# Looked-up rows on 128 partitions, written from two halves; stacked high parts in PSUM

## The edit

The gathered rows now lie field after field over 128 partitions, in 10 gathers for each tile instead of 11 on 117 partitions. `gathered` has two halves for even and odd tiles, which are written to HBM directly, by three transfers for each tile; the write stands at the head of SyncE's turn. The copy to `leaving` is gone. The lookup of a tile may begin when the half's last tile is written. Of a stacked unit ScalarE makes two copies: the upper rows' high part goes to a PSUM bank, and VectorE subtracts it from there; the lower rows' goes to `stacked`.

```diff
...
+SLOTS = -(-FIELDS * SAMPLES // P)
+FULL = FIELDS * SAMPLES // SLOTS
...
-        ids_sb = sb("ids_sb", [GP, TILES * SLOTS], I32)
-        offsets_sb = sb("offsets_sb", [GP, SLOTS], I32)
-        rows_sb = sb("rows_sb", [GP, SLOTS], I32)
-        gathered = sb("gathered", [GP, SLOTS * DIM])
-        leaving = sb("leaving", [GP, SLOTS * DIM])
+        ids_sb = sb("ids_sb", [P, TILES * SLOTS], I32)
+        offsets_sb = sb("offsets_sb", [P, SLOTS], I32)
+        rows_sb = sb("rows_sb", [P, 2, SLOTS], I32)
+        gathered = sb("gathered", [P, 2, SLOTS * DIM])
...
+        stacked_ps, stacked_ps_end = ps[HALF:P, 7, :], ps[HALF:P, 0, :]
...
-            def look_up(t):
-                nc.gpsimd.tensor_tensor(rows_sb[:], ids_sb[:, bass.ds(t * SLOTS, SLOTS)], offsets_sb[:],
+            def look_up(tile, half):
+                nc.gpsimd.tensor_tensor(rows_sb[:, half, :], ids_sb[:, bass.ds(tile * SLOTS, SLOTS)], offsets_sb[:],
                                         ALU.add).then_inc(rows_ready, 1)
-                pool.wait_ge(rows_ready, t + 1)
-                pool.sem_inc(rows_seen, 1)
-            def gather(first, end):
+            def gather(tile, half, first, end):
+                if first == 0:
+                    pool.wait_ge(rows_ready, tile + 1)
+                    pool.sem_inc(rows_seen, 1)
                 for j in range(first, end):
                     nc.gpsimd.indirect_dma_start(
-                        gathered[:, DIM * j:DIM * (j + 1)], None, table[:, :],
-                        bass.IndirectOffsetOnAxis(ap=rows_sb[:, j:j + 1], axis=0),
-                    ).then_inc(tile_gathered, 16)
+                        gathered[:, half, DIM * j:DIM * (j + 1)], None, table[:, :],
+                        bass.IndirectOffsetOnAxis(ap=rows_sb[:, half, j:j + 1], axis=0),
+                    ).then_inc(tile_gathered[half], 16)
+            def rows_free(tile, half):
+                pool.wait_ge(x0_written[half], 8 * WRITES * (tile - half))
+            EARLY, MIDWAY = 7, 9
             pool.wait_ge(ids_loaded, 32)
-            look_up(0)
-            gather(0, SLOTS)
-            pool.wait_ge(leaving_ready, 1)
-            look_up(1)
-            gather(0, SLOTS)
+            for tile in range(2):
+                look_up(tile, tile)
+                gather(tile, tile, 0, SLOTS)
+            rows_free(2, 0)
+            look_up(2, 0)
             low_parts(START, "1b")
-            pool.wait_ge(leaving_ready, 2)
-            look_up(2)
-            gather(0, 2)
+            gather(2, 0, 0, SLOTS)
+            rows_free(3, 1)
+            look_up(3, 1)
             low_parts(START, "1d")
-            gather(2, SLOTS)
-            with pool.Fori(0, TILES - 3) as t:
+            gather(3, 1, 0, EARLY)
+            def turn(t, half):
                 low_parts(t, "2b")
-                pool.wait_ge(leaving_ready, t + 3)
-                look_up(t + 3)
-                gather(0, 1)
+                gather(t + 3, 1 - half, EARLY, MIDWAY)
                 low_parts(t, "2d")
                 low_parts(t, "1b")
-                gather(1, 3)
+                gather(t + 3, 1 - half, MIDWAY, SLOTS)
+                rows_free(t + 4, half)
+                look_up(t + 4, half)
                 low_parts(t, "1d")
-                gather(3, SLOTS)
+                gather(t + 4, half, 0, EARLY)
+            with pool.Fori(0, TILES - 5, 2) as t:
+                for half in range(2):
+                    turn(t + half, half)
+            with pool.Fori(TILES - 4, TILES - 3) as t:
+                low_parts(t, "2b")
+                gather(t + 3, 1, EARLY, MIDWAY)
+                low_parts(t, "2d")
+                low_parts(t, "1b")
+                gather(t + 3, 1, MIDWAY, SLOTS)
+                low_parts(t, "1d")
             with pool.Fori(TILES - 3, TILES - 1) as t:
                 for unit in POOL_LOWS[1]:
...
-            def write_x0(tile):
-                sp.wait_ge(leaving_ready, tile + 1)
-                for r in reversed(range(GROUPS)):
-                    n = DIM * (SLOTS if r < GROUPS - 1 else LAST_SLOTS)
-                    sp.dma_start(x0_rows(tile, r * SLOTS * DIM, [[TILE, FIELDS], [FIELDS * TILE, 2], [1, n]]),
-                                 leaving[FIELDS * r:FIELDS * (r + 1), 0:n].unsqueeze(1).to_broadcast([FIELDS, 2, n])
-                                 ).then_inc(x0_written, 16)
+            def write_x0(tile, half):
+                sp.wait_ge(tile_gathered[half], 8 * SLOTS * (tile - half + 2))
+                n = SLOTS * DIM
+                sp.dma_start(x0_rows(tile, 0, [[n, HALF], [FIELDS * TILE, 2], [1, n]]),
+                             gathered[0:HALF, half, :].unsqueeze(1).to_broadcast([HALF, 2, n])).then_inc(x0_written[half], 16)
+                sp.dma_start(x0_rows(tile, HALF * n, [[n, FULL - HALF], [1, n]]), gathered[HALF:FULL, half, :]
+                             ).then_inc(x0_written[half], 16)
+                rest = FIELDS * TILE - FULL * n
+                sp.dma_start(x0_rows(tile, FULL * n, [[rest, 1], [1, rest]]), gathered[FULL:FULL + 1, half, 0:rest]
+                             ).then_inc(x0_written[half], 16)
...
-            def reload_rotations(t, turn, ahead):
-                sp.wait_ge(prod_ready, count(FORMED, turn, "0b"))
-                sp.wait_ge(x0_written, 16 * GROUPS * t + 16 * GROUPS * (ahead + 1))
-                load_rotations(t + ahead)
-            write_x0(0)
-            sp.wait_ge(x0_written, 16 * GROUPS)
+            def reload_rotations(tile, half):
+                sp.wait_ge(x0_written[half], 8 * WRITES * (tile - half + 2))
+                load_rotations(tile)
+            write_x0(0, 0)
+            sp.wait_ge(x0_written[0], 16 * WRITES)
             load_rotations(0)
             for letter in SPREAD:
                 load_spread(0, letter)
-            write_x0(1)
+            write_x0(1, 1)
...
-            reload_rotations(0, START, 1)
-            def reload(t):
-                for letter in "bacd":
+            sp.wait_ge(prod_ready, count(FORMED, START, "0b"))
+            reload_rotations(1, 1)
+            def reload(t, half):
+                write_x0(t + 2, half)
+                for letter in SPREAD:
                     reload_spread(t, letter)
-                write_x0(t + 2)
-                reload_spread(t, "e")
-                reload_rotations(t, t, 2)
-            with sp.Fori(0, TILES - 2) as t:
-                reload(t)
+                reload_rotations(t + 2, half)
+            with sp.Fori(0, TILES - 3, 2) as t:
+                for half in range(2):
+                    reload(t + half, half)
...
             def stacked_low_parts(t, unit):
-                dve.wait_ge(hi_ready, count(HIGHS, t, unit))
+                dve.wait_ge(stacked_hi_ready, 2 * count(HIGHS, t, unit, (STACKED,)))
                 nc.vector.tensor_tensor(stacked[HALF:P, :], prod[HALF:P, slot(t, unit[0] + "e"), UNIT - 1, :],
-                                        stacked[HALF:P, :].bitcast(F32), ALU.subtract).then_inc(own_lo_ready, 1)
+                                        stacked_ps_end if t is END else stacked_ps, ALU.subtract
+                                        ).then_inc(own_lo_ready, 1)
...
                 if kind == STACKED:
-                    dst, src = stacked[:, :], prod[:, slot(t, formed), UNIT - 1, :]
-                else:
-                    hi = own_hi if kind == OWN else pool_hi[:, (n - 1) % POOL_RING, :, :]
-                    dst, src = hi[0:rows, 0:end - first, :], prod[0:rows, slot(t, unit), 0:end - first, :]
+                    src = prod[:, slot(t, formed), UNIT - 1, :]
+                    copy((stacked_ps_end if t is END else stacked_ps).bitcast(F32R), src[HALF:P, :]
+                         ).then_inc(stacked_hi_ready, 1)
+                    copy(stacked[0:HALF, :], src[0:HALF, :]).then_inc(stacked_hi_ready, 1)
+                    return
+                hi = own_hi if kind == OWN else pool_hi[:, (n - 1) % POOL_RING, :, :]
+                dst, src = hi[0:rows, 0:end - first, :], prod[0:rows, slot(t, unit), 0:end - first, :]
                 copy(dst, src).then_inc(hi_ready, 1)
-            def take_x0(tile, first=False):
-                act.wait_ge(tile_gathered, 16 * SLOTS * (tile + 1))
-                if not first:
-                    act.wait_ge(x0_written, 16 * GROUPS * tile)
-                copy(leaving[:], gathered[:]).then_inc(leaving_ready, 1)
...
-            take_x0(0, first=True)
             copy_rep(0)
             high_parts(START, "0a", GP)
             factor1(START)
             direct0(0)
             high_parts(START, "1b")
-            take_x0(1)
             for unit in ("1c", "1d", "1s"):
                 high_parts(START, unit)
-            def turn(t, writes):
+            def turn(t):
                 copy_rep(t + 1)
                 high_parts(t, "0a", GP)
                 outputs1(t, t)
                 high_parts(t, "2b")
-                if writes:
```

(35 more changed lines are left out.)

## The program it belongs to

```python
e = jnp.stack([tbl_0[ids[:, 0]], ..., tbl_38[ids[:, 38]]], axis=1)      # 1024 x 39 x 16
xk = x0 = e
for idx, (W, b) in enumerate(params):                                    # W: 39 x fk x 128
    z = jax.nn.relu(jnp.einsum('bhd,bkd,hks->bsd', x0, xk, W) + b[None, :, None])
    if idx != n_layers - 1:
        xk = z[:, :64, :]
        direct.append(z[:, 64:, :])
    else:
        direct.append(z)
z = jnp.sum(jnp.concatenate(direct, axis=1), axis=-1)                    # 1024 x 256
h = jnp.concatenate([z, dense_ctx], axis=1)
h = jnp.maximum(h @ W_top1 + b_top1, 0.0)
h = jnp.maximum(h @ W_top2 + b_top2, 0.0)
y = h @ W_top3
```

## The kernel as it stood

| | before |
|---|---|
| time, median of 3 | 1343.71 us (1343.3 to 1347.51) |
| the profiled execution | 1344.36 us, its span 1342.5 us |
| TensorE busy | 1251.4 us (93%) |
| VectorE busy | 1184.4 us (88%) |
| GpSimd busy | 974.1 us (73%) |
| ScalarE busy | 596.0 us (44%) |
| granted clock, mean | 0.991 |
| transfers | 242.03 MB, 180 GB/s |

### One profiled run, no edit

One profiled execution on the slowest core, in us unless ns is written; L12 is line 12 of the kernel. 1 busy time (PEld: TensorE's weight loads), 2 busy tenths in 40 slices (PEclk: granted clock), 3 DMA queues, 4 the chain that ended last, 5 costly groups with the idle time before them and its releaser, 6 DMA issues.

```text
span 1342.5 us, 14145 instructions
## 1 busy us (share of the span) xinstructions
PE 1251.4 (93%) x3892; PEld 725.6 (54%) x3892; DVE 1184.4 (88%) x630; ACT 596.0 (44%) x578; POOL 974.1 (73%) x516
## 2 busy tenths in 40 slices
PE   2789999999999999999998999999999899999999
PEld 1345555555555555555555555555555555555555
DVE  1689999989899999999998999999999899999992
ACT  1234444444444444444443444444444344444462
POOL 6387777777777777877777877877778677777440
PEclk9899999999999999999999999999999999999999
DMA  5966667766666776656677666667766656776600
GB/s 163 218 188 177 176 180 218 220 182 179 167 163 193 220 220 187 184 174 176 172 212 205 185 178 179 172 186 220 218 178 186 180 144 197 220 210 180 183 25 1
DMA packets 72881, 242.03 MB, mean 180 GB/s; under 512 B 18666, under 2 KB 36479, under 8 KB 52746
## 3 DMA queue, kind: packets, MB, share of 16 engines
q1 hardware_dynamic: 61610, 239.25, 63.5%
q0 software_dynamic: 11264, 2.70, 2.4%
HBM read 236.73 MB, written 5.12 MB: 180 GB/s over the span
## 4 chain that ended last, share of the span: by engine, by line
DVE 32%; issue 24%; DMA 18%; POOL 12%; SPq 7%; PE 5%; ACT 2%; DVEq 1%; POOLq 0%; ACTq 0%
DVE prod L462 22%; DMA x_spread<-x_rows 12%; POOL pool_lo L275 6%; POOL gathered L290 5%; SPq L371 5%; DVE own_lo L470 5%; DVE stacked L477 5%; DMA x_rot<-x_rows 3%; DMA x_rows<-leaving 2%; PE ps L624 1%; DMA gathered<-table,rows_sb 1%; ACT stacked L725 1%; PE ps L629 0%; PE ps L631 0%; PE ps L630 0%
## 5 line engine op out<-in xcount | busy, mean ns | idle before, releaser
L462 DVE TENSOR_TENSOR prod<-x_spread,ps 128x2048 f32<-128x2048 f32 (+1 forms) x352 | 719.3, 2089 | 90.6 <-ACT ps L722 64.3
L275 POOL TENSOR_TENSOR pool_lo<-prod,pool_hi 128x2048 fp32r<-128x2048 f32 x128 | 584.0, 4563 | 197.7 <-ACT pool_hi L725 197.5
L624 PE MATMUL ps<-prod,w_sb 128*128 128x512 f32 (+1 forms) x1408 | 641.8, 601 | 18.9 <-DVE prod L462 17.8
L290 POOL DMA_INDIRECT gathered<-table,rows_sb x352 | 382.1, 1086 | 124.7 <-issue 97.2
L624 PEld LDWEIGHTS ps<-prod,w_sb 128*128 128x128 f32 (+1 forms) x1408 | 264.7, 191 | 309.5 <-issue 263.5
L725 ACT ACTIVATE pool_hi<-prod 128x2048 fp32r<-128x2048 f32 x128 | 244.8, 1912 | 304.9 <-DVE prod L462 304.8
L629 PE MATMUL ps<-pool_lo,w_hi 128*128 128x512 f32 x512 | 235.7, 460 | 8.6 <-POOL pool_lo L275 8.4
L631 PE MATMUL ps<-pool_hi,w_hi 128*128 128x512 f32 x512 | 201.8, 394 | 0.0
L630 PE MATMUL ps<-pool_hi,w_lo 128*128 128x512 f32 x512 | 201.0, 393 | 0.0
L725 ACT ACTIVATE own_hi<-prod 117x1536 fp32r<-117x1536 f32 x64 | 108.9, 1701 | 163.8 <-DVE prod L462 163.7
L477 DVE TENSOR_TENSOR stacked<-prod,stacked 64x512 fp32r<-64x512 f32 x64 | 161.0, 2516 | 5.6 <-ACT stacked L725 1.4
(11 more groups left out here) (57 smaller groups left out, 430.4 us busy)
## 6 DMA issues: line engine op xcount, KB each, us to landing
x_spread<-x_rows SPq DMA_DIRECT2D x288, 256.0 KB, 7.2
x_spread<-x_rows SPq DMA_DIRECT2D x128, 512.0 KB, 7.6
x_rot<-x_rows SPq DMA_DIRECT2D x32, 936.0 KB
x_rot<-x_rows SPq DMA_DIRECT2D x32, 702.0 KB
x_spread<-x_rows SPq DMA_DIRECT2D x32, 384.0 KB, 4.4
x_spread<-x_rows SPq DMA_DIRECT2D x64, 192.0 KB, 5.1
x_rep<-x_rows SPq DMA_DIRECT2D x32, 234.0 KB
gathered<-table,rows_sb POOLq DMA_INDIRECT x352, 2.7
```

The costliest lines, as they stand in the source:

```text
L275: nc.gpsimd.tensor_tensor(pool_lo[:, i, 0:end - first, :], prod[:, slot(t, unit), 0:end - first, :], pool_hi[:, i, 0:end - first, :].bitca ...
L290: nc.gpsimd.indirect_dma_start(gathered[:, DIM * j:DIM * (j + 1)], None, table[:, :], bass.IndirectOffsetOnAxis(ap=rows_sb[:, j:j + 1], ax ...
L462: last = nc.vector.tensor_tensor(prod[0:rows, slot(t, unit), c - first:c - first + m, :], left(rows, c, m), right(rows, c, m), ALU.mult)
L624: mm = nc.tensor.matmul(out_ps, w_native[rows, c - native_first, :], prod[rows, slot(t, unit), c - first, :], start=begin, stop=finish)
```

## On the chip

New time over old: 0.9632, so faster.

| | before | after |
|---|---|---|
| median | 1343.51 us (1340.69 to 1347.51) | 1293.75 us (1288.04 to 1301.74) |
| ratio | | 0.9632, 95% interval 0.9569 to 0.9695 |
| span of the profiled execution | 1342.5 us | 1299.9 us (its time 1301.74 us) |
| one turn (below) | 39.2 us | 37.6 us |
| VectorE busy in one turn | 36.3 us | 32.9 us |

By the medians the kernel is 50 us faster. A turn has 117 matmuls (44 native, 69 split, 4 stacked), so the count of matmuls between 200 and 1,200 us gives its length: 2981 before, 1000 x 117 / 2981 = 39.2 us, and 3112 after, 37.6 us.

A forecast was written before the change was run, and what follows sets the result against it. VectorE's work and waits set the 39.2 us turn, with TensorE's 36.5 us as floor; 31 turns x 2.2 = 68 us plus 2 us at the start gave 1343.7 - 70 = 1273 us, 1245 to 1308 in 8 of 10 cases.

The forecast's parts named there:

- the stacked subtraction is held until GpSimd ends: VectorE's 64x512 subtraction, 2.48 us, was held by GpSimd's; with the high part read from PSUM, about 0.6 us.
- 3.8 us of VectorE's turn go: Two stacked subtractions a turn, each about 1.9 us shorter, take 3.8 us off VectorE's turn.
- ScalarE's two copies: ScalarE gains one small copy per stacked unit; no cost given in the turn, as it is busy 44% of the span.
- Few turns are that bad: ScalarE's copy waited for the gathers, delaying relus and VectorE's products, ready 6 us; said to be this bad in few turns.
- The sum: Over 31 turns, 2.2 us each gives 68 us, plus 2 us at the start: 1343.7 - 70 = 1273 us.
- I take 37.0: Length of a turn after the change, from 39.2 us: just above TensorE's 36.5, with spread loads and GpSimd's chain near.
- TensorE's stream of 36.5 us: Floor of a turn: native matmuls 19.3 us, split ones 15.9, stacked ones about 1.3.
- close behind: Spread loads and GpSimd's chain stand just behind TensorE's 36.5 us floor, so the turn was taken as 37.0.
- 2 us at the start: Ahead of the turns, one gather less and the dropped copy save 2 us.
- The other side: SyncE's row writes precede spread loads; gathers landing 5 us late would delay each turn's loads, giving 1381 us; slower: 0.04.

## Afterwards

### Why the prediction was right, and where its size was off

The prediction was 1273 us, in a range of 1245 to 1308; 1293.75 us were measured. The direction and the place were right, the gain was taken 20 us too large: 70 us against 50.

The main cause: the change took two waits out of every turn. The first: VectorE's stacked subtraction (the low part of the unit that holds 64 rows twice) was held until GpSimd's subtraction ended, 2.48 us against 0.69 once one input lay in PSUM, twice a turn. The second: ScalarE stood before its copy of the gathered rows until the gathers had landed (107 us in 1,000), so that VectorE waited 51 us in 1,000 for ScalarE's relus; that copy is gone. With only the subtraction's high part in PSUM the kernel took 1323.38 us, 0.985 of before's time, with only the rows' part 1329.27 us, 0.992, with both 0.963. A turn was 38.6 us with the first alone, 38.4 with the second alone, and fell from 39.2 to 37.6 with both. By the ratios the parts give 2.3% alone and 3.7% together. In the traces of single executions more of it adds up: 0.60 and 0.70 us of a turn alone, 1.54 together. So each part hid some of the other's gain; how much, these runs don't settle.

Point by point:

- That the stacked subtraction is held until GpSimd ends and would fall to about 0.6 us: right, 0.69 us. "3.8 us of VectorE's turn go": 2 x 1.79 = 3.6, and VectorE's work in a turn fell from 36.3 to 32.9. With that alone the turn fell by only 0.6 us: VectorE's waits for reloads (the transfers that bring the spread and rotated rows back) rose from 20 to 68 us in 1,000, and 19 us of waiting for ScalarE's two copies came up, which the prediction took as free since ScalarE is busy 44% of the span.
- That ScalarE's wait for the gathers was a small matter ("Few turns are that bad"): wrong. When the kernel with the high part in PSUM was also freed of that wait (ScalarE's copy taken from a weight buffer), its ratio went from 0.985 to 0.969. VectorE stood behind ScalarE once in each of 25 turns between 200 and 1,200 us, twice for 6 us and else for 0.6 to 2.7, 2.0 on the mean. What a queue in order costs is seen in the mean of the wait, not in how rare its worst case is.
- The sum took the turn to fall by 2.2 us ("I take 37.0"), 68 us in all. In the traces it fell by 1.54, 46 us in thirty turns. The execution of the median has no trace; if it lost ahead of the loop what the traced one lost, its turn fell by about (50 + 6 - 2) / 30 = 1.8 us, an estimate. TensorE's stream of 36.5 us was read rightly (the two starts it cites are 0.22 us apart and not 0.23, but others are 0.23): with reloads of one chunk instead of three or four TensorE was busy all of 1,000 us and the turn 36.6. But it was not the next limit. A circle of two reloads and the products between them takes 37.6 us; VectorE's waits for reloads rose from 20 to 83 us in 1,000, and with the small reloads the kernel after took 1269 us. What the prediction had as "close behind" stood in front. That this is near the 1273 predicted is chance: a turn shorter than the 37.0 of the sum and a longer start.
- "2 us at the start": wrong in sign. The first product of layer 0 began 2 us earlier (31.74 us against 33.90), but then ten gathers instead of two stood ahead of a low part of GpSimd's; TensorE waited 10.63 us for it instead of 1.62, and the first turn's stacked subtraction began 6 us later. These are 8 of the 20 us that were missed, read from the traces; no run puts the order back.
- The other side, writes at the head of SyncE's queue that delay all reloads: didn't happen in the turns. The writes were issued at 718.92 us, and the reloads behind them began at 727.60, when VectorE's product ended at 727.58; SyncE's 26 waits for the gathers in 1,000 us were each followed by a wait for VectorE's product (27 of them).

The gap between 0.969 and 0.963 (ten gathers instead of eleven, GpSimd's lookahead, or the order of the writes) isn't settled: an eleventh gather put back gave 0.9685, with an interval that overlaps both.

### What to carry to other kernels

In a turn that repeats, write down the circle of every resource, a buffer's reload as well: product, issue, landing, next product. What the engines' busy times leave free can already be owned by such a circle, as here, and an estimate that jumps from VectorE's limit to TensorE's passes over it. Before pricing two parts of a change, ask whether one hides the other: here the parts alone gave 1.5% and 0.8%, and both 3.7%. And read the lines ahead of the loop in the diff as well: here an order of gathers and a low part cost 8 us there, once.

### What the runs showed of the hardware

- The hold goes both ways. After the change GpSimd's lookup of 128x10 numbers began at 710.48 us and ended at 712.47, when VectorE's subtraction with two inputs in SBUF (710.12 to 712.40) ended. The mean of this lookup from 200 to 1,200 us is 1.72 us in the kernel after, and 0.21 in the kernel before. Ahead of the loop it took 2.25 us in the kernel before as well, at 62.21 us, beside a VectorE subtraction of the same kind (60.63 to 64.39). What the hold costs in time, no run here shows.
- Small transfers suffer behind large ones. In the kernel before, from the end of the last gather of a tile on GpSimd to ScalarE's copy that waits for it went 4.5 us on the mean of 25 turns between 200 and 1,200 us; it was 6.8 in the longest (711.12 to 717.88). With reloads of one chunk it was 2.2 (in one turn 717.38 to 719.81). Of what happens in between the traces show no more than this difference.
- The granted clock fell while TensorE stood idle. In the kernel after it was idle from 67.88 to 78.51 us, and the granted clock fell from 1.00 (68 to 70 us) to 0.50, the level of 1.2 GHz, where it was from 72 to 84 us. There split matmuls began 0.43 us apart; from 90 to 100 us, at 1.00, they began 0.23 us apart.
